# Second roundings by halves of 2048 columns, and a reordered seam, in a fused gated-scan and quantized-FFN kernel

## What was changed

Roundings, offsets and transposes of stage B are done on halves of 2048 columns in place of quarters of 1024. Up to tile 10, VectorE takes `ln2` in one piece of 4096 columns, and does `finish(n-1)` and `quant2(n)` after `ln2(n)` and not inside the next one or two; ScalarE's `act_r1` moves with it. At the seam the offset of the second layer norm is loaded ahead of the first four stores of x, which wait for the four gelus of tile 0; the offset has a semaphore of its own, waited for ahead of its addition; a dummy gelu on ScalarE stands at the end of stage A. In stage A the last 32 roundings of weights follow the slot's product, their signs come one slot later, and two of the 24 weight products move from VectorE to ScalarE. The diff, cut to its core:

```diff
-    return 48 + (j - 96) // 2
+    return 48 + (j - 96) * 15 // 32
+TURN = 10
+WQ_DVE = (0, 1, 3, 4, 6, 7, 9, 10, 12, 15, 16, 18, 21, 22)
+WQ_ACT = (2, 5, 8, 11, 13, 14, 17, 19, 20, 23)
...
 a_vector, in slot s:
-                        if job_slot(k) == s and job(k)[0] == "round":
+                        if k < 96 and job_slot(k) == s and job(k)[0] == "round":
                             round_item(k)
...
                     v.tensor_tensor(KS[:, s % 2, :], PS[3 * (s % 2) + 2][:, :], KS[:, s % 2, :],
                                     A.mult).then_inc(s_mul, 1)
+                    for k in range(96, 128):
+                        if job_slot(k) == s:
+                            round_item(k)
...
 a_scalar, in slot s, and behind the last one:
+                        elif job_slot(k) + (1 if k >= 96 else 0) == s:
+                            sign_item(k)
...
+                sc.activation(SCR[:, :], CST[:, 0:1], ACT.Gelu)
                 atb(NSLOT - 1)
...
 b_gpsimd:
+                g.wait_ge(s_mmq, NSLOT)
+                g.dma_start(BL2[:, :], bl2_h[:, :]).then_inc(s_bl2, 16)
+                g.wait_ge(s_gel, 4)
                 for n in range(4):
                     store_x(n)
-                g.wait_ge(s_mmq, NSLOT)
-                g.dma_start(BL2[:, :], bl2_h[:, :]).then_inc(s_g2l, 16)
...
 b_sync, sp_qx2:
-                    for c in range(4):
-                        sync.wait_ge(s_q2, 4 * n + c + 1)
+                    for c in range(2):
+                        sync.wait_ge(s_q2, 2 * n + c + 1)
...
                         sync.dma_start_transpose(
-                            QX2F[:, n % 2, 8 * c:8 * (c + 1), :],
-                            QX2[:, 1024 * c:1024 * (c + 1)]).then_inc(s_qt[c], 16)
+                            QX2F[:, n % 2, 16 * c:16 * (c + 1), :],
+                            QX2[:, 2048 * c:2048 * (c + 1)]).then_inc(s_qt[c], 16)
...
 b_vector, ln2:
                     if n == 0:
-                        v.wait_ge(s_g2l, 32)
+                        v.wait_ge(s_g2l, 16)
                         v.wait_ge(s_mmq, NSLOT)
-                    for c in range(4):
-                        e = slice(1024 * c, 1024 * (c + 1))
+                    parts = 2 if n > TURN else 1
+                    for c in range(parts):
+                        e = slice(H // parts * c, H // parts * (c + 1))
                         if n >= 1:
-                            v.wait_ge(s_r2, 4 * (n - 1) + c + 1)
+                            v.wait_ge(s_r2, 2 * (n - 1) + 2 // parts * (c + 1))
                         p = v.scalar_tensor_tensor(U2[:, e], H1[:, r, e], TA[:, 2:3], G2[:, e], A.subtract, A.mult)
                     p.then_inc(s_h1f, 1)
-                    if n >= 1:
-                        for c in range(4):
+                    if n > TURN:
+                        for c in range(2):
                             quant2(n - 1, c)
...
+                    if n == 0:
+                        v.wait_ge(s_bl2, 16)
                     v.scalar_tensor_tensor(U2[:, :], U2[:, :], TA[:, 9:10], BL2[:, :], A.mult, A.add)
                     v.drain()
-                    if n >= 2:
+                    if n > TURN:
                         finish(n - 2)
...
 b_vector, the loop over tiles:
                     ln2(n)
+                    if 1 <= n < TURN:
+                        finish(n - 1)
+                    if n == 0:
+                        for c in range(2):
+                            quant2(n, c)
                     if n + 3 < NTL:
                         ln1_scales(v, n + 3)
+                    if 1 <= n < TURN:
+                        for c in range(2):
+                            quant2(n, c)
...
 b_scalar, the loop over tiles (round2 takes 2048 columns):
+                    if 2 <= n <= TURN:
+                        act_r1(sc, n + 1)
...
                     if n >= 1:
-                        for c in range(4):
+                        for c in range(2):
                             round2(n - 1, c)
-                        if n + 2 < NTL:
+                        if TURN <= n < NTL - 2:
                             act_r1(sc, n + 2)
```

More of the change, by code:

```diff
@@ L138, in build_program @@
         s_q2 = SEM("s_q2")
-        s_qt = [SEM(f"s_qt{c}") for c in range(4)]
+        s_qt = [SEM(f"s_qt{c}") for c in range(2)]
         s_m2 = SEM("s_m2")
@@ L148, in build_program @@
         s_g2l = SEM("s_g2l")
+        s_bl2 = SEM("s_bl2")
         W1T = SB("w1t", [128, 8, H], FP8)
@@ L258, in a_gpsimd, with wait_wq @@
             def a_gpsimd(g):
+                def wait_wq(K):
+                    if K in WQ_DVE:
+                        g.wait_ge(s_wqd, WQ_DVE.index(K) + 1)
+                    else:
+                        g.wait_ge(s_wqa, WQ_ACT.index(K) + 1)
                 def load_w(h, c, b):
@@ L264, in a_gpsimd @@
                     if c >= 16:
[L265 to L269, removed]
+                        wait_wq(c - 16)
                     load_w(wq_h, c, c % 16)
@@ L275, in a_gpsimd @@
                     else:
[L276 to L280, removed]
+                        wait_wq(16 + c if c < 8 else c)
                     load_w(w1_h, c, b)
@@ L439, in a_vector @@
                 v.wait_ge(s_kload, 48)
-                for K in (0, 1, 3, 4, 6, 7):
+                for K in WQ_DVE[0:6]:
                     wq_item(K)
@@ L464, in a_vector @@
                                     A.mult).then_inc(s_mul, 1)
+                    for k in range(96, 128):
+                        if job_slot(k) == s:
+                            round_item(k)
                     if i == 0:
                         if j <= 3:
-                            wq_item(3 * j + 9)
-                            wq_item(3 * j + 10)
+                            for K in WQ_DVE[6:]:
+                                if K // 3 == j + 3:
+                                    wq_item(K)
                             stats_tile(m0 + j)
@@ L474, in a_vector @@
                             norm(m0 + 1)
-                            wq_item(3 * j + 9)
-                            wq_item(3 * j + 10)
+                            wq_item(21)
+                            wq_item(22)
                     elif i + 1 < NG:
@@ L520, in atb, with wq_act @@
                                   bias=B2C[:, j:j + 1]).then_inc(s_atb, 1)
-                def wq_act(n):
-                    K = 3 * n + 2
+                def wq_act(K):
                     b = K % 16
@@ L549, in a_scalar @@
                     xr_out(m)
-                wq_act(0)
-                wq_act(1)
+                wq_act(2)
+                wq_act(5)
                 for s in range(NSLOT):
@@ L571, in a_scalar @@
                     if s <= 5:
-                        wq_act(s + 2)
+                        for K in WQ_ACT[2:]:
+                            if K // 3 == s + (3 if K % 3 == 1 else 2):
+                                wq_act(K)
                     for k in range(128):
-                        if job_slot(k) == s:
-                            if job(k)[0] == "sum":
+                        if job(k)[0] == "sum":
+                            if job_slot(k) == s:
                                 sum_item(k)
-                            else:
-                                sign_item(k)
+                        elif job_slot(k) + (1 if k >= 96 else 0) == s:
+                            sign_item(k)
                     if s == 59 or s == 60:
                         act_r1(sc, s - 59)
+                sc.activation(SCR[:, :], CST[:, 0:1], ACT.Gelu)
                 atb(NSLOT - 1)
@@ L619, in a_tensor @@
                         if i == 0:
-                            if q == 2:
-                                t.wait_ge(s_wqa, j + 1)
+                            if 3 * j + q in WQ_DVE:
+                                t.wait_ge(s_wqd, WQ_DVE.index(3 * j + q) + 1)
                             else:
-                                t.wait_ge(s_wqd, 2 * j + q + 1)
+                                t.wait_ge(s_wqa, WQ_ACT.index(3 * j + q) + 1)
                         if s >= 2:
@@ L770, in quant2 @@
                 def quant2(n, c):
-                    v.wait_ge(s_r2, 4 * n + c + 1)
+                    v.wait_ge(s_r2, 2 * n + c + 1)
                     if n >= 1:
                         v.wait_ge(s_qt[c], 16 * n)
-                    v.tensor_scalar(QX2[:, 1024 * c:1024 * (c + 1)], QX2O[:, 1024 * c:1024 * (c + 1)],
+                    v.tensor_scalar(QX2[:, 2048 * c:2048 * (c + 1)], QX2O[:, 2048 * c:2048 * (c + 1)],
                                     -HALF, None, A.add).then_inc(s_q2, 1)
@@ L840, in round2 @@
                     if n >= 1:
-                        sc.wait_ge(s_q2, 4 * n)
-                    sc.activation(QX2O[:, 1024 * c:1024 * (c + 1)], U2[:, 1024 * c:1024 * (c + 1)], ACT.Identity,
+                        sc.wait_ge(s_q2, 2 * n)
+                    sc.activation(QX2O[:, 2048 * c:2048 * (c + 1)], U2[:, 2048 * c:2048 * (c + 1)], ACT.Identity,
```

(8 more changed lines are left out.)

## The program it belongs to

```python
def layer(x):                                  # x: (8, 4096, 1024) float32
    xn = layernorm(x)                          # no gain, no offset
    # gated scan
    q, kv, a = split(rmsnorm(xn, gamma) @ w_qkva.T, 3)
    a = sigmoid(a)
    kv_scan = scan(s_t = a_t * s_{t-1} + kv_t) # along the sequence
    attn = q * kv_scan
    # feed-forward, both products on fake-quantized data
    h = bitlinear(layernorm(xn, ln1_g, ln1_b), w1, b1)      # 1024 -> 4096
    h = layernorm(gelu(h), ln2_g, ln2_b)
    h = bitlinear(h, w2, b2)                                # 4096 -> 1024
    return x + attn + h

def bitlinear(x, w, b):
    s = 127 / max(|x|, per row)
    dqx = clip(round(x * s), -128, 127) / s
    t = 1 / mean(|w|)
    dqw = clip(round(w * t), -1, 1) / t
    return dqx @ dqw.T + b
```

## The kernel as it stood

| what | value |
|---|---|
| median of 3 runs | 1330.02 us (1325.88 to 1330.69) |
| profiled execution, its own time | 1335.78 us |
| its span (slowest core, core 1) | 1334.2 us |
| spans of the eight cores | 1314.6 to 1334.2 us |
| busy: TensorE matmul | 1272.7 us (95%) |
| busy: VectorE | 1065.9 us (80%) |
| busy: ScalarE | 744.6 us (56%) |
| TensorE busy from 0 to 100 us | 70.1 us |
| TensorE busy from 400 to 480 us | 63.1 us, granted clock 0.91 and 0.87 of full |
| TensorE busy from 520 to 1280 us | 760.0 us of 760 |

### One profiled run, no edit

One profiled execution on the slowest core, in us unless ns is written; L12 is line 12 of the kernel. 1 busy time (PEld: TensorE's weight loads), 2 busy tenths in 40 slices (PEclk: granted clock), 3 DMA queues, 4 the chain that ended last, 5 costly groups with the idle time before them and its releaser, 6 DMA issues.

```text
span 1334.2 us, 20231 instructions; the slowest of 8 cores (1314.6 to 1334.2 us)
## 1 busy us (share of the span) xinstructions
PE 1272.7 (95%) x6148; PEld 569.9 (43%) x6148; DVE 1065.9 (80%) x1734; ACT 744.6 (56%) x1091; POOL 135.5 (10%) x230
## 2 busy tenths in 40 slices
PE   3889999999997799999999999999999999999998
PEld 2344444444443344444444444444444444444443
DVE  6776787778683989898888888888888888888764
ACT  3668677874755564555554555544555544555541
POOL 3030022101220000010000000000000000000000
PEclk9999999999998899999999999999999999999999
DMA  9999399935799554655445565446465456443335
GB/s 281 307 290 320 92 295 323 288 126 163 221 227 140 137 112 102 132 115 131 98 100 123 106 123 124 96 104 124 101 126 122 96 108 119 77 82 65 65 71 103
DMA packets 253404, 197.99 MB, mean 148 GB/s; under 512 B 211824, under 2 KB 220016, under 8 KB 253040
## 3 DMA queue, kind: packets, MB, share of 16 engines
q0 software_dynamic: 32096, 117.46, 32.4%
q1 hardware_dynamic: 221056, 78.97, 29.5%
q10 hardware_dynamic: 144, 0.26, 0.1%
HBM read 105.96 MB, written 41.42 MB: 110 GB/s over the span
## 4 chain that ended last, share of the span: by engine, by line
PE 78%; DVE 9%; DMA 5%; DVEq 4%; issue 3%; ACT 1%; POOL 0%; ACTq 0%; SPq 0%; POOLq 0%
PE pp L893 29%; PE p L923 29%; PE pa L630 16%; DMA bl<-ln2b 2%; DMA w2f<-wq 2%; DVEq L459 2%; PE pp L889 1%; DVE u L758 1%; DVEq L360 1%; PE pp L914 1%; DVE ks L457 1%; DVE u L736 1%; PE pt L592 1%; DVE ta L762 1%; DMA xb<-x 0%
## 5 line engine op out<-in xcount | busy, mean ns | idle before, releaser
L893 PE MATMUL pp<-w1t,xf 128*128 128x512 fp8e4 x2048 | 458.9, 383 | 0.0
L923 PE MATMUL p<-w2f,qx2f 128*128 128x512 fp8e4 x1920 | 419.3, 379 | 0.9 <-DVE outf L788 0.9
L825 ACT ACTIVATE h<-pp,st_d 128x1024 bf16<-128x1024 f32 x128 | 142.4, 1113 | 383.0 <-PE pp L893 383.0
L630 PE MATMUL pa<-xrf,wqt 128*128 128x512 bf16 x1536 | 339.7, 381 | 6.6 <-DVE ks L457 3.8
L893 PEld LDWEIGHTS pp<-w1t,xf 128*128 128x128 bf16 x2048 | 196.5, 98 | 245.9 <-issue 22.6
L923 PEld LDWEIGHTS p<-w2f,qx2f 128*128 128x128 bf16 x1920 | 187.8, 98 | 227.7 <-issue 1.4
L630 PEld LDWEIGHTS pa<-xrf,wqt 128*128 128x128 bf16 x1536 | 149.5, 98 | 183.6 <-issue 11.7
L736 DVE SCALAR_TENSOR_TENSOR u<-h,ta,g 128x1024 f32<-128x1024 bf16 x128 | 155.9, 1280 | 22.2 <-DMA bl<-ln2b 11.5
L842 ACT ACTIVATE qx2o<-u,cst,st_s 128x1024 f16<-128x1024 f32 x128 | 148.0, 1226 | 31.4 <-DVEq L768 31.4
L834 ACT ACTIVATE sqj<-h 128x1024 bf16<-128x1024 bf16 x128 | 135.2, 1057 | 19.2 <-ACT h L825 0.9
L758 DVE SCALAR_TENSOR_TENSOR u<-u,ta,bl 128x4096 f32<-128x4096 f32 x32 | 143.5, 4485 | 2.4
(11 more groups left out here) (121 smaller groups left out, 900.4 us busy)
## 6 DMA issues: line engine op xcount, KB each, us to landing
wst<-w POOLq DMA_DIRECT2D x44, 512.0 KB, 6.6
xb<-x SPq DMA_DIRECT2D x36, 512.0 KB, 8.7
w2f<-w POOLq DMA_DIRECT2D x32, 512.0 KB, 12.6
out<-xb POOLq DMA_DIRECT2D x31, 512.0 KB, 6.7
out<-outf POOLq DMA_DIRECT2D x31, 512.0 KB, 6.0
xb<-x POOLq DMA_DIRECT2D x28, 512.0 KB, 3.8
at_scr<-atb SPq DMA_DIRECT2D x16, 512.0 KB, 7.4
u<-w POOLq DMA_DIRECT2D x14, 512.0 KB, 8.3
```

The source lines that it names most:

```text
L630: mm = t.matmul(PS[3 * (s % 2) + q][:, :], WQT[:, 3 * j + q, c, :], XRF[:, i % 2, c, :], start=(c == 0), stop=(c == 7))
L825: sc.activation(H1[:, r, 1024 * c:1024 * (c + 1)], PP[g % 3][:, :], ACT.Gelu, scale=ST_D1[:, n:n + 1], accum_out=GT[:, r, 0, c:c + 1]).the ...
L893: mm = t.matmul(o[h], XF1[:, r, k, :], W1T[:, k, 1024 * c + 512 * h:1024 * c + 512 * (h + 1)], start=False, stop=(k == 7))
L923: mm = t.matmul(P[:, 512 * h:512 * (h + 1)], QX2F[:, r, k, :], W2T[:, k, 512 * h:512 * (h + 1)], start=(k == 0), stop=(k == 31))
```

## On the chip

New time over old: 1.019, so slower.

The changed kernel takes 1356.0 us (median of its runs) against 1330.07 us before: the ratio is 1.019, 95% interval 1.0171 to 1.0209. It is slower by 26 us. In some executions one die runs at a lower granted clock and takes longer (one of four here, 1412.8 us): the medians of all runs include these, and ratios and profiles are of the others alone. The profiled execution took 1353.1 us; its span on the slowest core (core 7) is 1351.5 us, and the eight cores lie between 1343.4 and 1351.5 us.

What follows compares the result with a forecast made beforehand. TensorE was taken to bound the kernel, 1272.7 of 1334.2 us busy. Minus 13 us at the seam, minus 2 at the start and plus 3 at the tail gave about 12 to 14 us less: 1317 us, between 1307 and 1327.

Steps and rivals of the forecast that it cites:

- slack: Tiles 1 to 9: output, scales, offset and transposes make about 13 us, under the next first layer's 14.7 us, so nothing shows.
- strongest way to be slower: Tiles 1 to 9: slack too thin, larger transposes make TensorE wait about 3 us per tile, 1343 us; slower given 0.07.
- The seam: Before second(0): chain 11 to 12 us earlier by fetching the offset first, some 2 from transposed tile 1; minus 13.
- The start: Kernel start: two products fewer on VectorE, 1.14 us each, take about 2 us from waits behind the normalized rows.
- The tail: Last tile: rounding, offset and transpose by halves lengthen its latency, plus 3 us.

## Afterwards

### Why the prediction was wrong

The forecast was 12 to 14 us faster, near 1317 us; the kernel became 26 us slower, 1356.0 us.

**The main cause: a slack that was priced by an undisturbed transpose.** The forecast said that output, scales, offset and transposes after a second layer make about 13 us, under the 14.7 us of the next first layer, so that "nothing shows". This step failed. Call first(n) and second(n) the two products of tile n on TensorE; second(n) reads what the transposes deliver. Counted from the start of first(n+2), the offset of the second rounding (`quant2`) has its first half done 7.0 us in (median over the cores, tiles 2 to 9), and TensorE wants the first transposed half at 14.6 us: 7.6 us are left. With the row transfers held back, that half lands 4.4 us after its issue and both halves after 6.9 (6.8 to 7.6). But the output and the scales that now come just before release three row transfers of 512 KB, and among those the first half takes 9.0 us (6.7 to 12.7) and both 11.2 (8.7 to 14.9). So TensorE waits in tile after tile: 17.2 us idle between second(0) and second(12) against 1.4 before (medians over the cores), and that stretch takes 364.3 us instead of 343.5. Three runs bind this to its parts. With the old order put back from tile 2 on and nothing else, the kernel takes 1337.0 us. With the new order kept and the row transfers held until the transposes have landed, it takes 1335.0 us. With order and transfers kept and only the transposes cut into quarters again, it takes 1338.6 us. The order put alone into the kernel before, with quarters, costs 6 us, and from second(0) to second(9) nothing (258.0 us, as before). So it takes all three: a new order that issues the transposes late, transfers that the same order sets off just ahead, and a first piece of 2048 columns.

The forecast did name this as its strongest way to be slower, with 3 us of waiting in each of nine tiles, 27 us in all, and 1343 us. These twelve tiles lost 20.8 us; that the time is 1356 and not 1343 us comes from the seam, which gave 4.9 us in place of 13, and from the roundings of weights, both below. It gave "slower" a chance of 0.07, on a slack of under 2 us summed from rows of a kernel in which the transposes ran ahead of those transfers.

The Trainium skill ("DMA: Bandwidth & Descriptors", section "Queues, rings and completion order") says that each DMA engine takes its queues in turn, a packet from each. The traces fit that: among the row transfers the first half took 9.0 us from issue to landing, and 4.4 us when these were held. The turns themselves no row here shows.

**What the old order had that the slack did not show.** Before, the transposes are not only early, they gain on TensorE: the first piece of that offset is ready 13.0 us ahead of second(2) and 19.2 us ahead of second(6), since VectorE's work for a tile is shorter than TensorE's (169.9 us busy of the 200 from 600 to 800 us). The new order ties tile n to the output of tile n-1, and the lead no longer grows: with the row transfers held it was 7.7 us at second(2) and 7.6 at second(6).

**The wait slows the clock too.** The granted clock between 520 and 560 us is 0.96 of full instead of 1.00. Two stretches of the changed kernel, just behind a wait of 4.55 us (us, busy us and instructions of PE, PEld, DVE, ACT and POOL, granted clock, DMA share, GB/s):

```profile
541.80:545.00 3.20, 3.20 (x9) 1.19 (x10) 3.13 (x2) 0.00 (x0) 0.00 (x0) 0.57 0.95 198
545.00:549.00 4.00, 4.00 (x21) 1.78 (x19) 3.19 (x4) 0.48 (x1) 0.00 (x0) 1.00 0.21 42
```

TensorE had stood idle, and the granted clock is 0.57 in the first stretch, mostly the 1.2 GHz level, and 1.00 (2.4 GHz) in the next. The 64 matmuls of this second(n) took 15.33 us instead of 13.98. The Trainium skill ("TensorE: Matmul & The Clock Gate", Part 1) says that the clock follows how busy the engine has lately been; the trace agrees, as the two stretches show.

**The seam: right on one core, too large for the rest.** The forecast took 13 us from the wait for the second layer norm's offset (11.5 us) and for a transposed tile. On the slowest core of the profile, from which these rows come, the way from the end of stage A (the gated scan) to second(0) was 68.3 us before; on the others it was 54.0 to 59.2, and their wait for the offset was at most 5.5 us, on two of them none. The median of that wait over the cores was 1.0 us. The step that failed is reading one core's row as the kernel's: the median won 4.9 us. The reordered loads did take the wait away, on all eight cores of the changed kernel. But the first rounding of the second layer came only 2.1 us earlier after stage A's end (35.9 against 37.9 us), and 2.9 us were won behind it (14.3 against 17.1 us to second(0)). That second part hangs on the order of the tiles: with the old one put back from tile 2 on and the seam as changed, these 14.3 us become 21.1, because ScalarE's rounding for tile 3 then waits 5.4 us for VectorE and TensorE stands 10.5 us for the gelus behind it. The forecast had counted on nothing from the order here. What the offset's load, the stores and the dummy gelu do one by one was not tried. Nor are the spans of the cores closer in the changed kernel, as its profile alone would say (8 us apart, against 20 in the profile before): over more runs they lie 8, 12 and 16 us apart in the changed kernel and 9.6 us before (median of 26).

**The start: right.** Two weight products fewer on VectorE were to save 2 us. The first four slots take 27.2 us instead of 29.2 (median over the cores); with the order alone changed, and the products where they were, they take 29.1.

**The roundings of weights: counted as zero, cost 7 us.** With the old order put back, putting the last 32 roundings ahead of the scan again as well brought 1337.0 to 1330.15 us, and slots 48 to 60 of stage A from 82.3 to 76.1 us. In the changed kernel's chain a rounding that waits for its load, then the scales of the first layer norm, then the scan stand ahead of TensorE:

```profile
359.57 9.97 DMA wst<-w
...
369.63 0.06 DVE wst L424
...
371.68 1.28 DVE u L196
...
375.17 1.28 DVE ks L462
```

Before, that stretch of the chain was TensorE's own (93% of 340 to 395 us). Whether the pace, the place behind the product or the later signs do it was not tried apart.

**The tail: right, a little small.** Plus 3 us was forecast; second(28) to the end went from 75.4 to 79.6 us, 4.2 more. With only the transposes in quarters again the tail is still 79.3 us, and with the order alone and quarters throughout 75.2: the halves of the rounding and the offset cost it, not the transposes.

**The switch back at tile 10: not counted.** Second(9) to second(12) takes 85.5 us before and 90 to 91 in every kernel where the order switches back and the tiles before it run freely: TensorE waits some 3 us for an output, and the clock with it.

In sum, in medians over the cores: +4.3 in stage A, -4.9 at the seam, +20.8 in the first twelve tiles, +4.2 at the end, together +24.4 us.

### What to carry to other kernels

A slack of two microseconds summed from the durations of a quiet trace was no slack here: ask what the moved work sets off (here three row transfers, released by the very instructions put ahead of the transposes) and price the transfer in that company. Where a consumer can start on a first piece, as second(n) here, ask when that piece lands and not when the whole does: with quarters the whole landed no sooner, and TensorE hardly waited. And before a gain is read from the slowest core's waits, look at the same row on the other cores: the wait may belong to that core alone.

### What the runs showed of the hardware

A DMA transpose of 128x2048 landed 4.4 us after its issue ahead of the row transfers, and two in a row 6.8 to 7.6 us after the first issue; among three row transfers of 512 KB the first landed after 9.0 us in the median and both after 8.7 to 14.9. A transpose's row in SyncE's timeline ends before the data are there: in the held run both rows end 4.56 us after the first issue, and the second half landed 6.76 us after it. ScalarE's rounding of 128x2048 took 2081 ns against 1226 for 128x1024, so two quarters cost 371 ns more than one half (2 x 1226 - 2081), and VectorE's offset 688 against 420 ns: the halves save 0.7 us of ScalarE and 0.3 us of VectorE a tile. Between second(12) and second(28), where TensorE waits for neither engine, that changes nothing: both kernels take 455.9 us.
